# Flamingo gated blocks on one core: first key rows sent ahead of most query rows, pieces of the timetable shifted

**Profile.** The page is one execution under the profiler, slowest core; times in us unless marked ns, Lnnn a source line. Parts: engine busy times, 40 slices in busy tenths (PEclk is TensorE's granted clock), DMA queues, the critical chain, the costliest instruction groups (busy, mean ns, idle before and its releaser), DMA issues.

```text
span 3392.3 us, 113608 instructions
## 1 busy us (share of the span) xinstructions
PE 3147.3 (93%) x46796; PEld 1725.6 (51%) x46796; DVE 2746.9 (81%) x4687; ACT 2540.4 (75%) x5344; POOL 486.4 (14%) x980
## 2 busy tenths in 40 slices
PE   5888999999999999999999999999999999999887
PEld 2444554555545455554555545555554555555444
DVE  5667888888888888888888888888888888888784
ACT  2767877778787787777777787787877777787765
POOL 2111111111011111111111011111111111111100
PEclk6989999999999999999999999999999999999999
DMA  5413424323243431424323243431424333342210
GB/s 148 138 54 84 116 82 123 90 84 82 83 121 90 114 91 50 114 81 124 90 88 77 83 122 90 114 91 51 119 75 124 90 92 74 86 117 84 83 28 6
DMA packets 126580, 309.55 MB, mean 91 GB/s; under 512 B 18116, under 2 KB 76152, under 8 KB 126072
## 3 DMA queue, kind: packets, MB, share of 16 engines
q1 hardware_dynamic: 124920, 301.96, 31.7%
q10 hardware_dynamic: 1152, 0.33, 0.0%
HBM read 160.08 MB, written 142.15 MB: 89 GB/s over the span
## 4 chain that ended last, share of the span: by engine, by line
PE 63%; ACT 14%; DMA 8%; DVE 7%; issue 6%; POOL 1%; SPq 1%; DVEq 0%; ACTq 0%; POOLq 0%
PE PV L1461 19%; PE ST L1440 15%; PE MX L1408 11%; ACT probs L1007 9%; PE ST L1389 7%; PE MX L1389 6%; DMA key_rows<-kpart 5%; DVE mx L1152 4%; DMA KX<-key_rows 3%; ACT wide_a L1063 1%; PE MX L1420 1%; PE MX L1414 1%; POOL probs L857 1%; ACT kpart L967 1%; DVE wide_b L1271 1%
## 5 line engine op out<-in xcount | busy, mean ns | idle before, releaser
L1007 ACT ACTIVATE probs<-ST 128x512 f32<-128x512 f32 (+2 forms) x3584 | 1916.8, 587 | 596.2 <-PE ST L1440 589.6
L1152 DVE TENSOR_REDUCE mx<-MX 128x2 f32<-128x804 f32 x2048 | 1957.9, 991 | 303.4 <-PE MX L1408 281.3
L1461 PE MATMUL PV<-probs,VX 128*9 128x256 f32 x13312 | 1040.5, 384 | 1.9 <-issue 0.8
L1440 PE MATMUL ST<-QX,KX 64*128 64x256 f32 (+1 forms) x6656 | 799.4, 314 | 111.0 <-ACT probs L1007 71.7
L1408 PE MATMUL MX<-KX,QX 62*128 62x402 f32 x4096 | 843.4, 400 | 57.9 <-DVE mx L1152 21.3
L1440 PEld LDWEIGHTS ST<-QX,KX 64*128 64x128 f32 (+1 forms) x6656 | 539.8, 182 | 527.6 <-ACT probs L1007 429.4
L1408 PEld LDWEIGHTS MX<-KX,QX 62*128 62x128 f32 x4096 | 405.8, 187 | 357.6 <-issue 148.2
L1461 PEld LDWEIGHTS PV<-probs,VX 128*9 128x9 f32 x13312 | 197.9, 88 | 314.0 <-issue 224.7
L844 POOL CAST npart<-nm 128x8 fp32r<-128x8 f32 x192 | 37.3, 194 | 1150.6 <-DVE nm L1167 900.3
L825 POOL TENSOR_TENSOR kpart<-kpart 128x512 f32<-128x512 f32 (+1 forms) x128 | 132.9, 1038 | 295.7 <-ACT kpart L968 295.6
L857 POOL TENSOR_SCALAR_AFFINE_SELECT probs<-probs 128x512 f32<-128x512 f32 x128 | 81.4, 636 | 649.6 <-ACT probs L1007 649.5
(11 more groups left out here) (189 smaller groups left out, 2613.9 us busy)
## 6 DMA issues: line engine op xcount, KB each, us to landing
key_rows<-kpart SPq DMA_DIRECT2D x64, 1601.0 KB, 8.5
KX<-key_rows SPq DMA_DIRECT2D x256, 400.2 KB, 5.5
query_rows<-qpart SPq DMA_DIRECT2D x128, 256.0 KB, 2.4
QX<-query_rows SPq DMA_DIRECT2D x64, 256.0 KB, 4.4
ctx<-in_ctx SPq DMA_DIRECT2D x32, 384.0 KB
QS<-query_rows SPq DMA_DIRECT2D x32, 256.0 KB, 6.5
KS<-query_rows SPq DMA_DIRECT2D x32, 256.0 KB, 7.7
max_rows<-nT SPq DMA_DIRECT2D x384, 4.0 KB
```

Source lines behind the costliest of these rows:

```text
L1007: a.activation(probs[0:rows, slot % P_RING, half * cols:(half + 1) * cols], act_bank(t, unit)[0:rows, 0:cols], ACT.Exp).then_inc(act_free, 1)
L1152: v.reduce_max(mx[:, k, first:first + QT * 4 + 1:QT * 4], banks[:, :, 0:MXW[n % 4]], AX_X).then_inc(dve_free, 1)
L1440: last = t_.matmul(banks[half][0:n, pair * (T - lo):(pair + 1) * (T - lo)], score_operand(keys, h, slice(tile * P, tile * P + n)), score_o ...
L1461: last = t_.matmul(PV[32 * j:32 * j + D + 1, lo:T], vals[0:n, tile, h, :], probs[0:n, k % P_RING, at * (T - lo):(at + 1) * (T - lo)], star ...
```

**Starting point.**

| what | value |
|---|---|
| median of the runs | 3392.53 us |
| profiled execution | 3394.06 us, span 3392.3 us |
| TensorE matmul busy | 3147.3 us (93%) |
| VectorE busy | 2746.9 us (81%) |
| ScalarE busy | 2540.4 us (75%) |
| granted TensorE clock, mean of the span | 0.982 |
| moved by DMA | 309.55 MB |

**Reference program.**

```python
x = x + tanh(g_xattn[0]) * L0_xattn(layernorm(x), ctx_512)   # 16 heads of 8: causal self attention plus cross attention, then Wp
x = x + tanh(g_ffn[0])   * L0_ffn(layernorm(x))              # rmsnorm, 8-bit activations, ternary weights, 128 -> 512 -> 128, relu squared
x = x + tanh(g_xattn[1]) * L1_xattn(layernorm(x), ctx_512, ctx_512)   # 16 heads of 8, cross attention over 1601 keys
x = x + tanh(g_ffn[1])   * L1_ffn(layernorm(x))              # router, 8 experts (128 -> 256 -> 128, silu gate), top 2
```

**Patch.** In the first turn the fetch of KX's first quad goes right behind q0's rows, and Q0 goes ahead of q2. The 21 later weight loads are issued by SyncE only when the first context has landed. Pieces of the first turns (-1, 0, 1) and of the last (15 to 17) are shifted by one to four slots, some steady pieces by one or two slots, and MORE_LOAD changes how many maxima some slots get. The nT pieces of the first job of each layer come one slot (nT0.0) or four slots (nT1.0) after its last maximum instead of two. The gate of the first expert also waits for the up7 of the turn before.

```diff
--- before.py
+++ after.py
@@ -94,18 +94,18 @@
 
 
 BESIDE = [{
-    0: ["ctxT1.0", "ln2a", "Y1.3"], 1: ["ln2b"], 2: ["yT1"], 3: ["ctxT1.1"], 4: ["proj1"], 5: ["ln3a"], 6: ["xb1"],
-    8: ["xT1", "ln3b"], 10: ["xT2"], 12: ["qc1"], 13: ["val1.0", "router"], 14: ["route1"], 15: ["key1.0", "Y0.0"],
-    16: ["Y0.1", "val1.2"], 19: ["route2", "val1.1"], 20: ["route3", "key1.1"], 21: ["val1.3"], 22: ["key1.2"],
-    24: ["key1.3"], 28: ["gate0"], 29: ["up0"], 30: ["gate1"], 31: ["prT", "down0", "Y0.2"], 33: ["up1", "gate2"],
+    0: ["ctxT1.0", "ln2a", "Y1.3"], 1: ["ln2b"], 2: ["yT1"], 4: ["proj1", "ctxT1.1"], 5: ["ln3a"], 6: ["xb1"],
+    8: ["ln3b"], 10: ["xT2", "xT1"], 12: ["qc1"], 13: ["val1.0", "router"], 14: ["route1"], 15: ["key1.0", "Y0.0"],
+    16: ["Y0.1", "val1.2"], 18: ["route2", "val1.1"], 20: ["route3", "key1.1"], 21: ["val1.3"], 22: ["key1.2"],
+    24: ["key1.3"], 28: ["gate0"], 29: ["up0"], 30: ["gate1"], 31: ["prT", "down0"], 33: ["up1", "gate2", "Y0.2"],
     34: ["down1"], 35: ["Y0.3"], 39: ["up2"], 41: ["gate3"], 42: ["down2", "up3"], 43: ["gate4", "down3"],
-    44: ["Y0.4"], 45: ["up4"], 47: ["down4", "Y0.5"], 49: ["gate5"], 50: ["up5"], 51: ["gate6"], 52: ["down5"],
-    54: ["up6"], 56: ["gate7", "down6"], 57: ["up7"], 58: ["down7"], 59: ["downb", "Y0.6"]}, {
+    44: ["Y0.4"], 45: ["up4"], 47: ["down4"], 48: ["Y0.5"], 50: ["gate5"], 51: ["up5"], 52: ["gate6"], 53: ["down5"],
+    54: ["up6"], 56: ["gate7", "down6"], 57: ["up7"], 58: ["down7", "downb"], 59: ["Y0.6"]}, {
     0: ["ctxT0.0", "ln0a", "Y0.7"], 2: ["ln0b"], 3: ["yT0", "ctxT0.1"], 4: ["xb0"], 5: ["proj0", "key0.0"],
     7: ["ln1a"], 8: ["key0.1"], 10: ["xT0", "ln1b", "rms0"], 11: ["qc0"], 12: ["q0"], 13: ["quant0", "key0.2"],
     14: ["Y1.0", "k0"], 15: ["quant1"], 16: ["a1T"], 19: ["hid.0", "key0.3", "val0.0", "v0"], 21: ["hid.1"],
     22: ["sq"], 23: ["val0.1"], 25: ["val0.3", "ssq", "val0.2"], 26: ["rms1"], 27: ["Y1.1"], 28: ["quant2"],
-    29: ["quant3", "quant4"], 31: ["quant5"], 33: ["quant6"], 35: ["a2T.0"], 38: ["a2T.1"], 42: ["ffn"], 47: ["Y1.2"]}]
+    29: ["quant3", "quant4"], 31: ["quant5"], 33: ["quant6"], 34: ["a2T.0"], 37: ["a2T.1"], 42: ["ffn"], 49: ["Y1.2"]}]
 for _layer in range(2):
     for _job in JOBS[_layer]:
         _slot, _phase = _job.tile0 - TURN_AT, _layer
@@ -113,6 +113,11 @@
             _phase = 1 - _layer
             _slot += SLOTS[_phase]
         BESIDE[_phase].setdefault(_slot, []).insert(0, f"nT{_layer}.{_job.number}")
+
+
+MORE_LOAD = {
+    (0, 4): -1.0, (0, 18): 0.5, (0, 21): -0.5, (0, 25): 0.5, (0, 55): 0.5, (0, 56): 0.5, (1, 7): -0.5, (1, 32): 0.5,
+    (1, 47): 0.5, (1, 50): 0.5, (1, 51): -1.0}
 
 
 def vector_load(phase, slot):
@@ -137,7 +142,7 @@
         deadline = SLOTS[0] * job.layer + job.tile0 - LEAD
         places = [((slot % turn) >= SLOTS[0], slot % turn - SLOTS[0] * ((slot % turn) >= SLOTS[0]))
                   for slot in range(before + 1, deadline + 1)]
-        loads = [vector_load(*place) for place in places]
+        loads = [vector_load(*place) + MORE_LOAD.get(place, 0.0) for place in places]
         level = 0.0
         while sum(max(0.0, level - load) for load in loads) < len(order):
             level += 0.01
@@ -157,11 +162,13 @@
 
 
 SEND_AT = [{
-    0: ["keys0.3"], 7: ["ctx0", "x"], 11: ["q3"], 13: ["Q3"], 26: ["keys1"], 28: ["keys1.0"], 30: ["keys1.1"],
-    44: ["keys1.2"], 59: ["keys1.3", "out"]}, {
+    1: ["keys0.3"], 7: ["ctx0", "x"], 11: ["q3"], 13: ["Q3"], 27: ["keys1"], 29: ["keys1.0"], 34: ["keys1.1"],
+    45: ["keys1.2"], 59: ["out", "keys1.3"]}, {
     5: ["ctx1"], 9: ["q0"], 11: ["q1"], 15: ["q2"], 19: ["keys0"], 20: ["Q0"], 21: ["keys0.0"], 24: ["Q1"],
     25: ["Q2"], 28: ["keys0.1"], 40: ["keys0.2"]}]
 MAX_IN_AFTER = 2
+TURN_AFTER = {
+    "nT0.0": 1, "nT1.0": 4}
 
 
 SHORT_FFN = {"Y0.7": 1, "yT0": 2, "proj0": 3, "ln1a": 4, "ln1b": 6, "rms0": 6, "quant0": 8, "quant1": 9, "a1T": 11,
@@ -171,6 +178,19 @@
               "route3", "down0", "gate2", "up2", "prT", "down1", "gate3", "up3", "down2", "gate4", "up4", "down3", "gate5",
               "up5", "down4", "gate6", "up6", "down5", "gate7", "up7", "down6", "downb", "down7"]
 LAYER1 = {"ln2a": 27, "ln2b": 29, "xT1": 31, "qc1": 32, "q3": 33, "Q3": 35}
+
+
+SHIFTED = {
+    (NB, 0): {"downb": 3, "out": 1, "down7": 1, "ln3a": -1, "xb1": -1, "ln3b": -1, "router": -1, "route1": -1,
+             "route2": -1, "key1.2": 2, "key1.3": 2, "val1.1": 2, "val1.2": 2, "q3": -2, "val1.3": 1, "keys1":
+             1, "down2": -1, "xT2": -1, "up0": -1, "gate1": -1, "down0": -1, "up1": -1, "gate2": -1, "down1":
+             -1, "key1.1": 3, "qc1": -1},
+    (-1, 1): {"Q2": 3, "keys0.0": -3},
+    (1, 0): {"q3": -4, "Q3": -4, "qc1": -2, "xT1": -2, "ln2b": -2, "ln2a": -1},
+    (0, 1): {"a2T.0": -1, "keys0.0": 1, "v0": -2, "yT0": 1, "proj0": 1, "ln1b": 1, "rms0": 1, "hid.0": 1,
+             "hid.1": 1, "quant1": 1, "key0.0": 1, "key0.2": -2, "keys0": 1, "val0.0": 1, "q1": -1, "q2": -1,
+             "key0.1": -1, "key0.3": -2, "xT0": 1, "qc0": 1, "q0": 1, "k0": 1, "q0.": 1},
+    (NB - 1, 1): {"a2T.0": 1, "quant6": 2}}
 
 
 def moved_places():
@@ -203,6 +223,10 @@
     move((16, 0), (16, 1), experts)
     move((LAST, 0), (LAST, 0), {name: n for n, name in enumerate(LAST_ORDER)})
     move((LAST, 0), (LAST, 0), {"keys1.3": 0, "out": len(LAST_ORDER)})
+    for turn, shifts in SHIFTED.items():
+        for name, by in shifts.items():
+            to = moved[turn][name]
+            moved[turn][name] = (*to[:2], max(0, to[2] + by))
     return moved
 
 
@@ -211,7 +235,7 @@
 LOADS_LATER = {"s_gate": 33, "s_up": 35, "s_downw": 38, "s_downb": 41}
 FIRST_ORDER = {"ctxT0.0": 0, "ln0a": 1, "ctxT0.1": 2, "ln0b": 4, "key0.0": 6, "key0.1": 7, "key0.2": 8, "key0.3": 9, "xT0": 11, "qc0": 12,
                "q0": 13, "k0": 14, "v0": 15, "val0.0": 17, "val0.1": 18, "val0.2": 19, "val0.3": 20, "xb0": 28}
-FIRST_SENDS = {"keys0": 10, "q0": 14, "q1": 15, "q2": 16, "Q0": 17, "Q1": 18, "Q2": 19, "keys0.0": 21}
+FIRST_SENDS = {"keys0": 10, "q0": 14, "q1": 15, "Q0": 16, "keys0.0": 17, "q2": 18, "Q1": 19, "Q2": 20}
 MERGED = ((0, 1), (16, 0))
 MAXIMA_FROM = {(0, 1): {0: (0, 0, 36), 1: (1, 0, 2), 2: (1, 0, 3)}, (16, 0): {0: (15, 1, 37), 1: (15, 1, 46)}}
 OUT_NAMES = ("Y1.3", "yT1", "proj1", "ln3a", "ln3b", "xT2", "router", "route1", "route2", "route3", "prT", "downb", "out")
@@ -341,7 +365,7 @@
                             continue
                         if name[0:2] == "nT":
                             layer = int(name[2])
-                            n = last_step[t.i + t.at(phase, layer), layer, int(name[4])] + 2
+                            n = last_step[t.i + t.at(phase, layer), layer, int(name[4])] + TURN_AFTER.get(name, 2)
                             n = max(n, index.get((t.i, phase, slot), 0))
                         else:
                             key = "q0." if sends and name == "q0" and (t.i, phase) in ((0, 1), (FIRST, 1)) else name
@@ -635,6 +659,7 @@
             for dst, src in context_loads:
                 sp.dma_start(dst, src).then_inc(loaded_first, 16)
             sp.dma_start(x0[:, :, :], x_v[0]).then_inc(x_in, 16)
+            sp.wait_ge(ctx_in, 32 + BASE)
             for dst, src in loads:
                 sp.dma_start(dst, src).then_inc(loaded, 16)
 
@@ -1057,6 +1082,8 @@
                         tg, gb, hh = expert_buffers(t, e)
                         if e >= buffers_back(t):
                             act.wait_ge(dve_free, t.dve(f"up{e - buffers_back(t)}"))
+                        elif e == 0 and t.has(f"up{NE - 1}", 1):
+                            act.wait_ge(dve_free, t.dve(f"up{NE - 1}", 1))
 
                         for f in range(FT):
                             n = e * FT + f
```

**After the run.** The edit saved 0.76% of the run time.

The changed kernel takes 3368.25 us (median of 4 runs, 3360.48 to 3378.02) against 3392.95 us before (median of 4 runs): 24.7 us less, a ratio of 0.9924 with a 95% interval of 0.9910 to 0.9938, or 21 to 31 us. The profiled execution took 3378.02 us, the longest of the four, so its span of 3376.3 us shows only 16 us of the gain.

What follows compares the result with a forecast made beforehand. The first 50 us were taken as a chain of transfers and their issues, the steady turns as TensorE busy for 2652 of 2780 us. Start 8, steady turns 2, last turns 2: 3392.5 - 8 - 2 - 2 = 3380.5; predicted 3381 us, range 3366 to 3393.

Steps and rivals of the forecast that it cites:

- The first transfers: First 50 us: KX's first quad asked for at about 34 instead of 38.6, first maxima 6 to 7 us earlier.
- Weight loads held back for the context: Start: holding late weight loads until the context has landed frees the engines for it, 1 to 2 us, an estimate.
- The steady turns: Steady turns: spreading maxima and later key sends may save or cost half a us a turn; 2 us counted over the run.
- The last turns: Last 213 us, with 35 us of idle TensorE: reordering there may give 2 us.
- The strongest way to the other side: Some 14 steady turns: TensorE waits 1 us more in each for a bank; half the start's gain kept, 3402.5 us.

**Why the prediction was right, and which of its steps were wrong.**

The sign and the range held: 3381 us was predicted, with a range of 3366 to 3393, and 3368.25 was measured. The size was half of the measured one, 12 us for 24.7. Of the four terms that make up the 12, one was right in kind and near in size, one was too small, and two gave nothing that shows; a second wait, worth at least as much as the first when it is taken away by itself, was not in the sum at all. That the time came out inside the range is in part luck.

**The main cause.** It is the new order of sends in the first two turns, which takes away waits of TensorE for transfers and the low clock that goes with them. Up to the end of the thirteenth attention job, at 288 us before, the profile got 14.9 us shorter: 7.5 up to the end of the first job, from the first transfers; 3.9 behind the twelfth job, from a second wait in turn 1; and 3.5 between them, which no run takes apart. The rest is mainly the 13 steady turns, 8.1 us shorter where traces with equally many falls of the clock are compared. By medians: with the order of the first sends and the places of turns 0 and 1 alone the kernel took 3380.42 us, 12.5 less than before, of which the order of the first sends by itself gives 6.3 (3386.58 us). With the steady tables as well it took 3370.59, 22.0 less. Those tables by themselves gave 5.0 us (3387.87); they also put the sends of turn 1 into the order that takes most of the second wait away, so the two parts cannot be parted exactly.

**The first transfers, right.** The step was that KX's first quad is asked for at about 34 us instead of 38.6, that it no longer shares the engines with QS and KS, and that the first maxima start 6 to 7 us earlier and stay so. The quad was asked for at 33.81 and took 5.0 us to land instead of 9.0. The maxima started at 43.35 instead of 49.02, 5.7 us earlier, and with this order alone 6.1 us earlier, and the kernel took 3386.58 us, 6.3 less. The maxima wait for QX now. It landed later than the predicted 41 us because it took 6.8 us and not 4.0, with the quad's fetch and the other query rows under way. The low clock of the start ended sooner too: it stood at half for 44.4 us in all four traces with the new order (from 30.5 us on in the changed kernel), and for 51.2 us in all four with the old one (from 31.3 us on in the kernel before).

**Weight loads held back for the context, wrong.** This was to bring 1 to 2 us. The held loads were issued from 4.71 us instead of 4.26, and the context transposes start at 10.76 us in both kernels. So the context had landed by 4.71 us, and the wait held the loads back by only 0.45 us. This is read from the traces; no run left this wait alone out.

**The second transfer of the start, missed.** The prediction looked at the first 50 us only. In turn 1 TensorE stood 6.84 us ahead of the maxima at 276 us, for QX of layer 1. QX waits for its query rows to be written to memory, and these were sent behind the fetches of KX's quads, with which they shared the DMA engines: the rows were sent at 264.99 us, the last of the two quads landed at 269.16, and the rows took 5.4 us to land. Moving the query pieces up by four slots alone left 6.68 us (3394.60 us in one run), since the rows then went out between the two quads and took 6.2 us to land. With the rows ahead of both quads, and QX's fetch ahead of the second quad, in that turn alone, they landed in 2.4 us, the wait was 2.17 us, and the kernel took 3381.22 us instead of 3392.57, 11.3 less (5.8 to 13.2 by its interval). The stretch around the wait shrank from 28.44 to 21.57 us, 6.9 less for 4.7 us of wait, because the clock over it rose from 0.87 to 1.00; the rest of the 11.3 us lies elsewhere in the run. In its profile the steady turns, which the edit does not touch, are 4.9 us shorter as well, with one fall of the clock instead of four.

In the changed kernel the wait is 3.61 us and the clock 0.86 in the profiled execution, and 2.27 us and 0.92 with the last turns' shifts undone, so it takes some of this and not all. In the kernel before SyncE also stood 10.2 us ahead of the first quad's fetch until the key rows had landed, but that was not what held the query rows up: GpSimd finished them at 264.96 us, and they were sent at 264.99. The Trainium skill, "DMA: Bandwidth & Descriptors", section "Anatomy of one DMA — SWDGE (gpsimd) path", says that a wait on a semaphore is spent by the sequencer that issues the transfer, before it is sent, not by the DMA engines; those 10.2 us of SyncE agree.

**The steady turns, mis-sized.** The step counted 2 us over the run. The steady stretch of 13 turns took 2627.08 us with the new tables alone and 2635.13 with the old tables and the new start, with one fall of the clock in each: 8.1 less. The kernel before, with four falls, took 2640.55, so about 5 us of the difference to it go with falls of the clock. Turns with no fall took 202.71 us before (mean of 9), 201.95 with the tables alone (12), 201.88 in the changed kernel (5) and 201.47 with the last turns' shifts undone (10). One kind of wait explains this in the main: TensorE's waits for the copy of an attention output (yt) went from 11.2 us to 0.5 with the tables alone, against 2.6 and 2.3 us of new ones; the 53.9 us for exponentials, which the prediction named first, did not move (54.0). That the yt waits are the cause is read from the trace and was not run by itself. By median the tables alone gave 5.0 us (2.0 to 9.5), and 9.8 on top of the new start (3380.42 to 3370.59 us).

**The last turns, wrong.** This step gave them 2 us. The last stretch took 235.79 us before, 235.72 in the changed kernel, and 234.55 with their shifts undone. The median with the shifts is 2.3 us lower (3368.25 and 3370.59), well inside both intervals, so a small gain is neither shown nor excluded.

**The strongest way to the other side** was that each steady turn loses 1 us to a bank that is not free. Turns at full clock got 0.8 to 1.2 us shorter.

What stays open is why single runs differ so much. Runs of the changed kernel spread over 17.5 us (4 runs), those without the last turns' shifts over 15.3 (6), those of the tables alone over 13.9 (12); with the old tables it was 10.5 (10), 5.1 (5), 6.5 (7), and 15.3 for the kernel before (23). Falls of the clock are part of it: the profiled execution of the changed kernel had eight of them in its steady turns, and its steady stretch, 2639.21 us, shows almost nothing of the gain, and of its four runs the longest had the lowest mean clock (0.980 at 3378.02 us) and the shortest the highest (0.987 at 3360.48). But they do not settle it, as the run with the highest mean clock among the six without the last turns' shifts (0.991) took 3374.05 us, and the shortest (3362.12) had 0.986.

**What to carry to other kernels.**

Order the sends by when their data is needed and not by when they can go out: a transfer that is sent behind large ones which are needed later pays for them twice, in its place on the queue and in its time to landing. Here the same query rows landed in 2.4 us ahead of the key quads and in 6.2 between them. Before a piece is moved up, look at the end of the producer, the issue and the landing, and ask which of the three holds the reader. Go through the whole ramp for such waits, not only the first, and price each with the clock that follows it. Compare two traces between events of the same work, and compare stretches with equally many falls of the clock.

**What the runs showed of the hardware.**

- Idle time of TensorE in the first turns was mostly paid twice. Behind the 6.84 us of wait at 276 us the granted clock was 0.56 over 5 us (2.4 GHz granted for a small part, 1.2 GHz for the rest). Over the eight traces, waits of 5.45 to 7.17 us at this place came with 6.8 to 10.2 us at 1.2 GHz, one of 3.61 us with 6.8, one of 2.27 us with 3.4, and one of 2.17 us with none. The Trainium skill, "TensorE: Matmul & The Clock Gate", section "HAM oscillation — how this bites in real kernels", describes waits for DMA that bring the clock down so that the work behind them starts slow; this case's rows agree.
- The clock also fell to 1.2 GHz, mostly for 3.4 us at a time, in steady turns in which TensorE was over 94% busy, in some turns and not in others of the same program: one to eight falls in the 13 steady turns of a trace. Turns of the changed kernel with one such fall took 203.15 us in the mean, and those without one 201.88.
- The same 256 KB fetch of QX took 4.0 us to land in the kernel before and 6.8 us when it was sent between a fetch of KX and more query rows. The 256 KB of query rows of turn 1 took 2.4 us when sent ahead of the fetches of KX and 6.2 us when sent between them.
- In the first turn of the changed kernel SyncE needed 2.46 us to issue two sends of query rows at 25.64 us, while the key rows sent at 23.01 us were still on their way, and 0.85 us for two more at 34.72 us, when they had landed. What made the first two slow was not tested.
